# Routed FFN: the adding transfers of one expert's tiles, with one semaphore per buffer in place of one for all

### Which function is being tuned?

```python
capacity = max(1, int(CAPACITY_FACTOR * T / E_r))
...
score = jnp.where(mask, aff, -1.0).T
_, sel_idx = jax.lax.top_k(score, capacity)
...
inp = flat_x[sel_idx]
out = jax.vmap(_ffn)(inp, routed_w1, routed_w2)
routed_sum = jnp.zeros_like(flat_x).at[sel_idx].add(out * w[:, :, None])
return (shared_sum + routed_sum).reshape(B, S, D)
```

### What does the change do?

One semaphore `added` becomes two, one for each buffer. GpSimd no longer waits behind an add. Before an add it waits, at an expert's first tile, for all adds of the experts in front, and at all other tiles for the earlier adds from the same buffer. VectorE waits for the buffer's earlier adds itself; `y_free` is now only raised once, when the shared expert's stores are done. After the last add GpSimd waits for all of them.

```diff
-        added = m.sem("added")
+        added = [m.sem(f"added{t}") for t in range(2)]
...
                 pool.wait_ge(y_set, 2 * (grp.tile + t) + 2)
+                if grp.i == 0 and t == 0:
+                    for k in range(2):
+                        wait(pool, added[k], 16 * (PER // 2) * (grp.n - 1))
+                else:
+                    wait(pool, added[s], 16 * (PER // 2 * (grp.n - 1) + (grp.at + t) // 2))
                 pool.sem_inc(passed, 1)
                 nc.gpsimd.tensor_copy(add_i[s][:, :], tokens[:, bass.ds(r, 1)]).then_inc(put, 1)
                 pool.wait_ge(put, r + 1)
                 pool.sem_inc(passed, 1)
                 nc.gpsimd.indirect_dma_start(out, bass.IndirectOffsetOnAxis(add_i[s][:, 0:1], 0),
-                                             y[s][0:M, :], None, compute_op=ALU.add).then_inc(added, 16)
-                pool.wait_ge(added, 16 * r + 16)
-                pool.sem_inc(y_free[s], 1)
+                                             y[s][0:M, :], None, compute_op=ALU.add).then_inc(added[s], 16)
...
             for t in range(PARTS[-1]):
                 scatter(last[-1], t)
+            for k in range(2):
+                pool.wait_ge(added[k], 16 * (PER // 2) * E)
...
-                    dve.wait_ge(y_free[s], round_at(grp, t) + 1)
+                    dve.wait_ge(y_free[s], 1)
+                    wait(dve, added[s], 16 * round_at(grp, t))
                     nc.vector.tensor_scalar(y[s][0:M, cols], ps2[0:M, half, 0:HALF], scale[:, bass.ds(r, 1)],
                                             None, ALU.mult).then_inc(y_set, 1)
```

### What did one profiled run look like?

The page is one execution under the profiler, slowest core; times in us unless marked ns, Lnnn a source line. Parts: engine busy times, 40 slices in busy tenths (PEclk is TensorE's granted clock), DMA queues, the critical chain, the costliest instruction groups (busy, mean ns, idle before and its releaser), DMA issues.

```text
span 4219.6 us, 71650 instructions
## 1 busy us (share of the span) xinstructions
PE 4113.0 (97%) x25930; PEld 3755.9 (89%) x25930; DVE 2500.4 (59%) x2916; ACT 1955.9 (46%) x2581; POOL 1240.4 (29%) x1264
## 2 busy tenths in 40 slices
PE   6999999999999999997999999999999999999997
PEld 6999999999999999996788788888898888988986
DVE  6999999999999999995434432222323323323331
ACT  6888888888888888873111111111212212212120
POOL 1444444444444444430000034540011111111111
PEclk9999999999999999998999999999999999999999
DMA  7889888888888988896232324234334433443332
GB/s 179 217 216 222 216 226 218 216 221 218 223 220 216 223 217 220 221 228 108 80 114 66 120 72 128 88 93 114 104 95 115 100 79 96 103 95 96 86 92 46
DMA packets 280369, 634.08 MB, mean 150 GB/s; under 512 B 45840, under 2 KB 111866, under 8 KB 280246
## 3 DMA queue, kind: packets, MB, share of 16 engines
q1 hardware_dynamic: 218582, 413.89, 32.0%
q0 software_dynamic: 61664, 218.41, 28.4%
HBM read 311.03 MB, written 170.16 MB: 114 GB/s over the span
## 4 chain that ended last, share of the span: by engine, by line
PE 48%; DMA 2%; DVE 2%; issue 1%; ACT 0%; SPq 0%; POOL 0%; DVEq 0%; ACTq 0%; POOLq 0%
PE mem_acc L1844 11%; PE mem_acc L1845 11%; PE mem_acc L1846 11%; PE moe_ps L1862 5%; PE moe_ps L1864 5%; PE moe_ps L1863 5%; PE moe_psT L1834 1%; DMA out<-moe_y,moe_add_i 1%; DMA moe_y<-out 1%; DMA out<-moe_y 1%; DVE moe_zl L1744 1%; ACT moe_zh L1518 0%; DVE moe_hid L1757 0%; DVE moe_y L1771 0%; DMA moe_zin<-zT_d 0%
## 5 line engine op out<-in xcount | busy, mean ns | idle before, releaser
L1844 PE MATMUL mem_acc<-moe_zh,moe_w1h 128*128 128x512 f32 (+2 forms) x2336 | 848.3, 363 | 22.5 <-issue 16.9
L1845 PE MATMUL mem_acc<-moe_zl,moe_w1h 128*128 128x512 f32 (+2 forms) x2336 | 846.5, 362 | 0.0
L1846 PE MATMUL mem_acc<-moe_zh,moe_w1l 128*128 128x512 f32 (+2 forms) x2336 | 843.9, 361 | 0.0
L878 PE MATMUL mem_acc<-att_kv_hi,att_tz_hi 128*128 128x288 f32 x2560 | 766.5, 299 | 40.3 <-DMA att_kv_lo<-att_kv 40.3
L879 PE MATMUL mem_acc<-att_kv_lo,att_tz_hi 128*128 128x288 f32 x2560 | 754.6, 295 | 0.0
L880 PE MATMUL mem_acc<-att_kv_hi,att_tz_lo 128*128 128x288 f32 x2560 | 754.6, 295 | 0.0
L1757 DVE TENSOR_TENSOR moe_hid<-mem_acc,moe_act_s 128x512 f32<-128x512 f32 (+2 forms) x148 | 91.7, 620 | 876.1 <-PE mem_acc L1846 839.6
L878 PEld LDWEIGHTS mem_acc<-att_kv_hi,att_tz_hi 128*128 128x128 f32 x2560 | 481.1, 188 | 52.0 <-issue 40.3
L1844 PEld LDWEIGHTS mem_acc<-moe_zh,moe_w1h 128*128 128x128 f32 x2336 | 440.0, 188 | 73.6 <-issue 23.5
L1846 PEld LDWEIGHTS mem_acc<-moe_zh,moe_w1l 128*128 128x128 f32 x2336 | 441.7, 189 | 50.0
L1845 PEld LDWEIGHTS mem_acc<-moe_zl,moe_w1h 128*128 128x128 f32 x2336 | 440.5, 189 | 49.7 <-issue 0.2
(11 more groups left out here) (205 smaller groups left out, 8108.8 us busy)
## 6 DMA issues: line engine op xcount, KB each, us to landing
att_kv_lo<-att_kv POOLq DMA_DIRECT2D x128, 1152.0 KB, 9.7
att_kT<-in_cT SPq DMA_DIRECT2D x64, 512.0 KB, 6.4
att_xn<-in_x SPq DMA_DIRECT2D x64, 512.0 KB, 8.3
out<-att_x SPq DMA_DIRECT2D x64, 512.0 KB, 7.2
z_d<-att_z SPq DMA_DIRECT2D x64, 512.0 KB, 5.9
zT_d<-att_zT SPq DMA_DIRECT2D x64, 512.0 KB, 8.6
moe_zin<-zT_d SPq DMA_DIRECT2D x64, 512.0 KB, 7.0
moe_y<-out SPq DMA_DIRECT2D x128, 256.0 KB
```

The costliest lines, as they stand in the source:

```text
L878: nc.tensor.matmul(acc, w_hi[:, cols], x_hi, start=start, stop=False, skip_group_check=True)
L1844: nc.tensor.matmul(acc, w1h[j][:, c, b, :], zh[:, c, 0:w], start=(c == 0), stop=False)
L1845: nc.tensor.matmul(acc, w1h[j][:, c, b, :], zl[:, c, 0:w], start=False, stop=False)
L1846: last = nc.tensor.matmul(acc, w1l[j][:, c, b, :], zh[:, c, 0:w], start=False, stop=(c == C - 1))
```

### How long did it take before?

| what | value |
|---|---|
| time, median of 3 runs | 4221.51 us (4219.62 to 4230.3) |
| the profiled execution's own time | 4221.36 us |
| its span in the profile | 4219.6 us |
| TensorE (PE) busy | 4113.0 us, 97% |
| VectorE (DVE) busy | 2500.4 us, 59% |
| ScalarE (ACT) busy | 1955.9 us, 46% |
| GpSimd (POOL) busy | 1240.4 us, 29% |
| GpSimd waits for adds before an index copy of an add, from 2900 us on | 274.8 us in 50 waits, longest 8.3 us |
| GpSimd waits for adds before an index copy of a gather, from 2900 us on | 120.3 us in 18 waits, longest 10.1 us |
| VectorE waits for GpSimd's release of `y`, from 2900 us on | 44.0 us in 12 waits, longest 7.1 us |
| TensorE waits for VectorE's scaling into `y` (L1776), whole span | 2.3 us in 2 waits |
| TensorE busy after 4201.00 us | 0.00 us |

### Faster or slower?

About level: a run takes 0.25% less time than it did.

| kernel | median, us | runs | lowest to highest, us |
|---|---|---|---|
| before | 4222.74 | 9 | 4219.48 to 4230.53 |
| after | 4212.70 | 9 | 4209.35 to 4214.95 |

The ratio of after to before is 0.9975, with a 95% interval from 0.9966 to 0.9983: 0.25% faster, 10.6 us of 4222.74 (7 to 14 us by the interval). The profiled execution of after took 4213.61 us, with a span of 4211.2 us; that of before had 4219.6 us.

What follows compares the result with a forecast made beforehand. TensorE was taken to bound the routed stage, with the add chain costing time only at the end. Saving 11.6 us there, less 0.4 for overlapping adds, gave 4221.5 - 11.2 = 4210.3 us, range 4205 to 4218.

Steps and rivals of the forecast that it cites:

- all of the gain there: End of the kernel, second products of the last six tiles: without the chain the end follows TensorE, 11.6 us saved.
- a TensorE that is busy for 160.00 of 160 us: Inside the routed stage TensorE never waits for the adds, so removing their waits gives nothing before the last first product.
- the adds follow TensorE's 5.5 us a tile: In the tail, adds leave at TensorE's 5.5 us a tile instead of one per 7.75 us.
- The sum: End of the kernel: last transfer at 4198.9 instead of 4210.5 us, then 9.1 us; 11.6 us saved, 11.2 after deduction.
- took off 0.4 us: End of the kernel: saving reduced by 0.4 us because two adds now overlap by about 1 us.
- Two buffers nearly suffice: In the tail, buffer wanted after 7.5 us, add needs about 7.8: VectorE 0.3 us late, hidden by second PSUM half.
- The way to end slower: Routed stage: overlapping adds slow each other and weight loads, TensorE stands about 1 us in 21 groups, 4231 us; slower: 0.04.

### Why was the prediction right or wrong?

**Where the time came from.** The main cause of the 0.25% is the end of the kernel, where the second products of the last six tiles follow one another: with the waits between adds gone only there, the kernel kept the whole gain (ratio 0.9975 to the kernel before, as with the full change), and its tail, from VectorE's first scaling of those tiles to the end, lasted 42.0 us in place of 53.3. With the waits gone everywhere but there, the ratio was 0.9996 (0.9987 to 1.0005) and the tail 53.7 us. The prediction put all of the gain there.

**Nothing in the rest of the stage.** The prediction argued from a TensorE that is busy for 160.00 of 160 us there. It held: the routed stage up to the tail took 1140.1 us before and 1140.5 us after, though GpSimd lost 370 us of waits for adds there. TensorE's only waits for a scaling before, 2.3 us in two, both lay in the tail. In seven traces, whatever the adds waited for, it took 1140.0 to 1141.0 us.

**Overlap, not only less overhead.** The prediction let the adds follow TensorE's 5.5 us a tile in place of a chain of 7.75 us. The chain has two parts, a landing of about 6.6 us and the copy and issue behind it. With the copies made ahead but every add still waiting for the one in front, they left 7.2 to 8.3 us apart and the tail was 51.9 us; with two in flight it was 41.6 us. So 10.3 of the 11.7 us need an add to be issued before the one in front has landed: about 6 us because a landing is longer than a tile, and about 4 us (an estimate) for the 0.7 to 1.5 us that passed between a landing and the next issue even with the copy made ahead. The Trainium skill, DMA: Bandwidth & Descriptors, section Rules for kernel authors, says of transfers and computation that a transfer should be issued early and waited for late, so that its fixed cost overlaps. These traces show the like for two transfers: each still took 6.5 to 7.0 us, but they left every 5.5 us. The same page of the Trainium skill, section Why a DMA increments its semaphore by 16 and not by 1, asks for one semaphore per transfer in flight; the change has that, and no run here had two in flight on one semaphore.

**The sum.** The prediction put the start of the last scaling 27.85 us after the second one (measured: 27.77), the transfer 1.9 us behind that start (measured: 1.99) and 9.1 us from there to the end (measured: 9.0), 11.6 us in all; the two traces show 11.7 us. It then took off 0.4 us because overlapping adds might slow the end. The trace of the change shows nothing of that term (9.0 us from the last issue to the end, 9.1 before). With the same tail and the waits kept elsewhere it was 9.4 us, and 9.2 us in both variants whose adds of the tail did not overlap, so a part of it, 0.2 us, may be there in some executions. With it the forecast was a saving of 11.2 us and 4210.3 us; the medians differ by 10.0 us, the ratio says 10.6 us, and the measured median of 4212.7 us lies 2.4 us above the point. Half of that is the kernel before, whose median was 1.2 us higher when it was measured again; the other half is within the interval of the ratio, 7 to 14 us.

**Two buffers nearly suffice.** The prediction had VectorE late by 0.3 us at a buffer, hidden by the second half of PSUM. Measured were 0.4, 0.7, 0.3 and 0.95 us at the four such places, the last behind an add that GpSimd took 0.76 us longer to issue; TensorE waited for none of it. The lateness was put too small, but it stayed hidden. How much room is left was shown by leaving out a third of the tail's matmuls: the tail shrank from 41.6 to 36.6 us and then the buffers held it at 4.7 us a tile. So TensorE sets the tail after the change, with 0.8 us a tile to spare. That is one execution.

**The way to end slower did not come about.** Overlapping adds were to slow one another and the weight loads. In the tail, the time from an add's issue to VectorE's start in its buffer was 6.5 to 7.0 us with the change (4179.95 to 4186.91 is the longest), against 6.5 to 6.6 us before (4178.87 to 4185.45) and 6.5 to 6.9 us in the two variants whose adds of the tail did not overlap. TensorE waited nowhere in the routed stage for a scaling after the change, and 2.3 us before. ScalarE's waits for loads of routed weights from 2900 us on, eight in each, were 44.5 us before and 49.8 us after; they were 43.5 us with the waits between adds kept outside the tail, and 50.2 us with them gone there. So the loads may have become a little later, one execution of each; TensorE did not feel it, as the stage took the same time.

**What the spans alone would have misled about.** The two profiled executions differ by 8.4 us only, 3.3 us less than the tail gives. Those 3.3 us arose before the tail, 2.3 of them in the shared expert, whose code is the same and which lies ahead of the first add. The parts of the span show this at once; the sum of the spans does not.

### What carries over to other kernels?

Where an engine's waits are taken away, ask which stretch of the kernel has somebody waiting for that engine: here 370 us of waits were worth nothing in 1140 us, while 25.6 us of waits in the last 53 us were worth 11.7 us. At the end of a kernel the chain of transfers runs at the larger of the producer's pace and the chain's; when a landing (6.6 us) is longer than the making of a tile (5.5 us), making the copy ahead gives little (1.4 of 11.7 us) and only a second transfer in flight gives the rest. To check a change of 0.3%, cut the traces at the same instructions and compare the parts, and when a serial variant turns out as fast as the overlapped one, look first whether its issues are really a landing apart.

### What did the runs show of the hardware?

Two adding transfers of 117 rows of 4 KB that overlap by 0.3 to 1.7 us hardly disturb each other: 6.5 to 7.0 us from issue to release of the buffer in the kernel after the change, against 6.5 to 6.9 us for adds that ran alone (the kernel before and the two variants with the adds of the tail in series). The longest overlap was in a variant in which only every second add waited for the one in front: its last two adds left 3.2 us apart, and the end of the span came 9.4 us behind the last issue, against 9.1 to 9.2 us without overlap.

The shared expert's stage, with the same code in the seven kernels traced (before, after and five variants), took between 1069.7 and 1087.3 us. Part of that is TensorE waiting for VectorE, which itself waits for the residual rows that are loaded from HBM. TensorE's waits for VectorE at that place, first in the kernel after the change, then in a variant with all adds in series (total us, times, longest):

```profile
PE moe_ps L1868 <- DVE moe_y L1776: 8.3, 10, 3.0
```

```profile
PE moe_ps L1869 <- DVE moe_y L1777: 15.7, 15, 3.3
```

The kernel before has 8.0 us there, so these waits do not explain the 2.3 us that the stage took longer after the change. The longest wait after the change falls into a stretch in which that execution fell back by 5.8 us: at 2842 us it was 3.3 us ahead of the one before, at 2914 us it was 2.5 us behind. It stands in the first of these rows of TensorE's timeline:

```profile
2872.88 0.79 PE L1868 MATMUL moe_ps<-moe_w2h,moe_hh 128*128 128x512 f32 x1 [2.99 <-DVE moe_y L1776]
...
2874.32 0.63 PE L1868 MATMUL moe_ps<-moe_w2h,moe_hh 128*128 128x512 f32 x1
2874.75 0.63 PE L1869 MATMUL moe_ps<-moe_w2l,moe_hh 128*128 128x512 f32 x1
...
2878.95 0.40 PE L1870 MATMUL moe_ps<-moe_w2h,moe_hl 128*128 128x512 f32 x1
2879.18 0.39 PE L1868 MATMUL moe_ps<-moe_w2h,moe_hh 128*128 128x512 f32 x1
```

And the busy times of 4 us behind the wait:

```profile
2872.00:2876.00 4.00, 3.12 (x7) 2.48 (x8) 1.50 (x2) 0.00 (x0) 0.00 (x0) 0.50 0.62 191
```

Behind the wait of 2.99 us the granted clock was 0.50, the lower level (1.2 in place of 2.4 GHz), and matmuls started 0.43 us apart; from 2878.95 us on they start 0.23 us apart again. The fourteen matmuls in between took 6.07 us in place of about 3.2 us, so the clock cost about 2.9 us, as much again as the wait, and the two together are the 5.8 us. In the kernel before, which has no such wait, the clock was 1.00 from 2845 to 2912 us. What makes the residual loads of one execution later than those of another was not tried and stays open.
